# Criss-cross attention: queries and keys of a pair of lines in the two halves of the partitions

**Profile.** How to read it: one execution, slowest core, us unless ns; L and a number is a source line. 1 busy time by engine, 2 the same in 40 slices (tenths; PEclk the granted TensorE clock), 3 DMA queues, 4 the chain that set the end, 5 groups by cost and what they waited for, 6 DMA issues and landing times.

```text
span 518.4 us, 10320 instructions; the slowest of 8 cores (513.1 to 518.4 us)
## 1 busy us (share of the span) xinstructions
PE 496.1 (96%) x3010; PEld 368.2 (71%) x3010; DVE 323.2 (62%) x661; ACT 190.5 (37%) x549; POOL 168.7 (33%) x140
## 2 busy tenths in 40 slices
PE   3999999999999999857999999999999999999997
PEld 2766666666666666526888888888888888888885
DVE  0655555555556666645666677667766677677773
ACT  0533333333333333533344244424442444244410
POOL 1000000000000000261664566466646664666470
PEclk9999999999999999987999999999999999999999
DMA  7999999999999999947274457435643574457222
GB/s 207 325 346 320 315 328 332 328 326 327 329 325 321 325 333 258 317 161 202 88 241 145 161 186 243 141 156 192 245 139 157 193 242 140 157 194 243 83 82 81
DMA packets 26699, 119.68 MB, mean 231 GB/s; under 512 B 3198, under 2 KB 3198, under 8 KB 16542
## 3 DMA queue, kind: packets, MB, share of 16 engines
q1 hardware_dynamic: 26646, 119.03, 69.6%
HBM read 85.39 MB, written 33.55 MB: 229 GB/s over the span
## 4 chain that ended last, share of the span: by engine, by line
PE 92%; DMA 4%; SPq 1%; DVE 1%; issue 1%; ACT 0%; DVEq 0%; ACTq 0%
PE ps_y L757 12%; PE ps_y L869 11%; PE ps_y L871 11%; PE ps_y L870 11%; PE ps_z L817 10%; PE ps_y L764 6%; PE ps_t L825 6%; PE ps_t L859 6%; PE ps_e L787 3%; PE ps_e L783 3%; PE ps_p L803 3%; PE ps_z L844 3%; PE ps_z L843 3%; PE ps_z L842 3%; DMA row_sums<-ost 2%; DMA tiles<-x_rows 1%
## 5 line engine op out<-in xcount | busy, mean ns | idle before, releaser
L389 POOL TENSOR_TENSOR x_lo<-tiles,x_hi 128x512 fp32r<-128x512 f32 x64 | 82.7, 1294 | 117.4 <-ACT x_hi L474 117.4
L869 PE MATMUL ps_y<-wv_hi,t_hi 128*128 128x512 f32 x256 | 105.9, 414 | 0.5 <-DVE t_lo L634 0.5
L871 PE MATMUL ps_y<-wv_hi,t_lo 128*128 128x512 f32 x256 | 100.5, 393 | 0.0
L870 PE MATMUL ps_y<-wv_lo,t_hi 128*128 128x512 f32 x256 | 99.8, 390 | 0.0
L481 ACT ACTIVATE t_hi<-ps_t 128x512 fp32r<-128x512 f32 x64 | 38.1, 595 | 154.9 <-PE ps_t L859 154.7
L395 POOL TENSOR_TENSOR xb<-tiles,gbv 128x512 f32<-128x512 f32 x64 | 82.6, 1292 | 1.2 <-DVE ost L664 1.2
L664 DVE SCALAR_TENSOR_TENSOR ost<-ps_y,scale,xb 128x512 f32<-128x512 f32 x64 | 47.9, 749 | 47.7 <-PE ps_y L871 46.0
L629 DVE COPY x_turned<-ps_t 128x512 f32<-128x512 f32 x32 | 22.1, 691 | 88.5 <-PE ps_t L825 88.5
L401 POOL TENSOR_TENSOR wv_lo<-xb,wv_hi 128x512 fp32r<-128x512 f32 x4 | 5.1, 1300 | 214.9 <-ACT wv_hi L491 214.9
L757 PEld LDWEIGHTS ps_y<-tiles,wqk 128*128 128x128 f32 x256 | 47.0, 194 | 37.7 <-issue 32.5
L757 PE MATMUL ps_y<-tiles,wqk 128*128 128x256 f32 x256 | 65.2, 398 | 8.6 <-DMA tiles<-x_rows 8.6
(11 more groups left out here) (59 smaller groups left out, 676.8 us busy)
## 6 DMA issues: line engine op xcount, KB each, us to landing
tiles<-x_rows SPq DMA_DIRECT2D x31, 1024.0 KB, 15.3
x_lines_in<-x_lines SPq DMA_DIRECT2D x32, 512.0 KB, 14.7
row_sums<-ost SPq DMA_DIRECT2D x64, 256.0 KB, 12.7
tiles<-x_cols SPq DMA_DIRECT2D x16, 1024.0 KB, 8.5
tiles<-row_sums SPq DMA_DIRECT2D x15, 1024.0 KB, 6.5
out<-ost SPq DMA_DIRECT2D x15, 1024.0 KB, 4.8
tiles<-x_rows SPq DMA_DIRECT2D x4, 256.0 KB, 7.3
xb<-w_v SPq DMA_DIRECT2D x1, 1024.0 KB, 16.1
```

Source lines behind the costliest of these rows:

```text
L389: nc.gpsimd.tensor_tensor(x_lo[:, r, :], x_col(c, r), f32(x_hi[:, r, :]), ALU.subtract).then_inc(xcl_ok, 1)
L869: nc.tensor.matmul(bank, t_hi[:, r, l], wv_hi[:, ck, :], start=ck == 0, stop=False)
L870: nc.tensor.matmul(bank, t_hi[:, r, l], wv_lo[:, ck, :], start=False, stop=False)
L871: last = nc.tensor.matmul(bank, t_lo[:, r, l], wv_hi[:, ck, :], start=False, stop=ck == CK - 1)
```

**Timings so far.**

- time, median of 3 runs: 525.09 us (524.76 to 594.61)
- the profiled execution's own time: 519.89 us
- its span, slowest core (fastest core): 518.4 us (513.1)
- PE busy: 496.1 us (96%)
- DVE, ACT, POOL busy: 323.2, 190.5, 168.7 us
- DMA: 119.68 MB, mean 231 GB/s
- chain that ended last: PE 92%, DMA 4%

**Computes.**

```python
# x: (4, 512, 128, 128) f32; Wq, Wk: (64, 512); Wv: (512, 512)
q = einsum('oc,bchw->bohw', Wq, x) + bq
k = einsum('oc,bchw->bohw', Wk, x) + bk
v = einsum('oc,bchw->bohw', Wv, x) + bv
energy_H = einsum('bchw,bciw->bhwi', q, k)      # along the column
energy_H = where(diag, -inf, energy_H)
energy_W = einsum('bchw,bchj->bhwj', q, k)      # along the row
attn = softmax(concatenate([energy_H, energy_W], -1), -1)
out = einsum('bciw,bhwi->bchw', v, attn[..., :128]) \
    + einsum('bchj,bhwj->bchw', v, attn[..., 128:])
return gamma * out + x
```

**Patch.** The queries and keys of a group now stand in one tile, `qk_row`, on all 128 partitions: the first pair of lines in partitions 0 to 63, the second in 64 to 127. In the row stage the four energy matmuls use contraction rows 0:64 or 64:128 by pair and output partitions 0:64 or 64:128 by line of the pair, and write to two PSUM banks by pair. The second bank is `ps_p`, which also takes the transposed exponentials, so the energies wait for its eviction. In the column stage neighbouring columns lie in different halves of the partitions and write to different banks. The copies to `qk_own` are done by GpSimd, and the two projections change places.

```diff
@@ -129,10 +129,8 @@
         x_lo = sb("x_lo", [P, LINES, C], F32R)
         t_hi = sb("t_hi", [P, LINES, C], F32R)
         t_lo = sb("t_lo", [P, LINES, C], F32R)
-        q_row = sb("q_row", [WH, 2, OWN])
-        k_row = sb("k_row", [WH, 2, GP])
-        q_own = sb("q_own", [P, HALF * H])
-        k_own = sb("k_own", [P, HALF * H])
+        qk_row = sb("qk_row", [P, 2, 2 * PAIRS * P])
+        qk_own = sb("qk_own", [P, 2, HALF * H])
         probs = sb("probs", [P, GP])
         pt_row = sb("pt_row", [P, 2, OWN])
         pt_hi = sb("pt_hi", [P, 2, GP], F32R)
@@ -144,7 +142,7 @@
         wv_hi = sb("wv_hi", [P, CK, C], F32R)
         wv_lo = sb("wv_lo", [P, CK, C], F32R)
         gbv = sb("gbv", [P, C])
-        bqk = sb("bqk", [CQ, 2])
+        bqk = sb("bqk", [P, 2])
         gam = sb("gam", [P, 1])
         ident = sb("ident", [P, P])
         mask = sb("mask", [P, GP])
@@ -221,6 +219,17 @@
         ztl_ok = sem("ztl_ok")
         y_mm = sem("y_mm")
         y_ok = sem("y_ok")
+
+        e_bank = [ps_e, ps_p]
+
+        def row_keys(g):
+            return qk_row[:, g.s, 0:PAIRS * P].rearrange("p (s n) -> p s n", s=2)
+
+        def row_queries(g):
+            return qk_row[:, g.s, PAIRS * P:2 * PAIRS * P].rearrange("p (s n) -> p s n", s=2)
+
+        def half_rows(half):
+            return slice(half * CQ, (half + 1) * CQ)
 
         def x_tile(g):
             return tiles[:, g.n % X_RING, :]
@@ -383,6 +392,22 @@
                                     fill=MASK, base=0, pattern=[[0, LINES], [-1, P]],
                                     channel_multiplier=1).then_inc(const_ok, 1)
 
+            def keep_own(g):
+
+                pool.wait_ge(upper_kept, 3 * (g.n + 1))
+                pool.wait_ge(lower_kept, 2 * (g.n + 1))
+                if g.n == 0:
+                    pool.wait_ge(const_ok, 4)
+                new = qk_row[:, g.s, :].rearrange("p (m n) -> p m n", n=P)[:, :, 0:WH]
+                new = new.rearrange("p (k s) (w b) -> p b k s w", k=2, b=2)
+                own = qk_own[:, :, :].rearrange("p k (w s h) -> p h k s w", s=2, h=H // 2)
+                for pair in range(PAIRS):
+                    for odd in range(2):
+
+                        wait(pool, own_ok, g.n * 4 + pair * 2 + odd)
+                        nc.gpsimd.tensor_copy(own[half_rows(odd), g.n * PAIRS + pair],
+                                              new[half_rows(pair), odd]).then_inc(own_ok, 1)
+
             def xc_low(c, r):
 
                 pool.wait_ge(xch_ok, c.line(r + 1))
@@ -401,6 +426,10 @@
                 nc.gpsimd.tensor_tensor(wv_lo[:, ck, :], xb[:, ck, :], f32(wv_hi[:, ck, :]),
                                         ALU.subtract).then_inc(wv_split, 1)
 
+            for g in range(NR):
+                keep_own(row(g))
+
+            pool.wait_ge(own_ok, NR * 4)
             for ck in range(CK):
                 wv_low(ck)
             c0 = group(NR)
@@ -425,12 +454,10 @@
                 act.wait_ge(qk_mm, g.n + 1)
                 wait(act, e_mm, g.n - 1)
                 wait(act, own_ok, (g.n - 1) * 4)
-                nc.scalar.activation(lines(k_row[:, g.s, :])[:, :, 0:WH],
-                                     ps_y[g.s][CQ:P, 0:OWN].rearrange("p (r n) -> p r n", r=LINES),
-                                     ACT.Identity, bias=bqk[:, 1:2]).then_inc(lower_kept, 1)
-                nc.scalar.activation(lines(k_row[:, g.s, :])[:, PAIRS:LINES, WH:P],
-                                     ps_y[g.s][CQ:P, OWN:OWN + PAIRS * WH].rearrange("p (r n) -> p r n", r=PAIRS),
-                                     ACT.Identity, bias=bqk[:, 1:2]).then_inc(lower_kept, 1)
+                for pair in range(PAIRS):
+                    nc.scalar.activation(row_keys(g)[half_rows(pair), :, 0:WH],
+                                         ps_y[g.s][CQ:P, pair * P:(pair + 1) * P].rearrange("p (s n) -> p s n", s=2),
+                                         ACT.Identity, bias=bqk[half_rows(pair), 1:2]).then_inc(lower_kept, 1)
 
             def exps(g):
                 if g.cols:
@@ -445,8 +472,8 @@
                     n, l = g.n * PAIRS + r, slice(r * P, (r + 1) * P)
                     top = both_top[:, r:r + 1] if g.cols else row_top[:, n:n + 1]
                     total = sum_a[:, r:r + 1] if g.cols else row_sum[:, n:n + 1]
-                    energy = masked if g.cols else ps_e
-                    last = nc.scalar.activation(probs[:, l], energy[:, l], ACT.Exp, bias=top, accum_out=total)
+                    energy = masked[:, l] if g.cols else e_bank[r][:, 0:P]
+                    last = nc.scalar.activation(probs[:, l], energy, ACT.Exp, bias=top, accum_out=total)
                 last.then_inc(exp_ok, 1)
 
             def pt_high(g):
@@ -541,39 +568,37 @@
                 dve.wait_ge(qk_mm, g.n + 1)
                 wait(dve, e_mm, g.n - 1)
                 wait(dve, own_ok, (g.n - 1) * 4)
-                nc.vector.tensor_scalar(q_row[:, g.s, :], ps_y[g.s][0:CQ, 0:OWN], bqk[:, 0:1], None,
-                                        ALU.add).then_inc(upper_kept, 1)
-                nc.vector.tensor_scalar(lines(k_row[:, g.s, :])[:, 0:PAIRS, WH:P],
-                                        ps_y[g.s][0:CQ, OWN:OWN + PAIRS * WH].rearrange("p (r n) -> p r n", r=PAIRS),
+                for pair in range(PAIRS):
+                    nc.vector.tensor_scalar(row_queries(g)[half_rows(pair), :, 0:WH],
+                                            ps_y[g.s][0:CQ, pair * P:(pair + 1) * P].rearrange("p (s n) -> p s n", s=2),
+                                            bqk[half_rows(pair), 0:1], None, ALU.add).then_inc(upper_kept, 1)
+
+                dve.wait_ge(lower_kept, 2 * (g.n + 1))
+                nc.vector.tensor_scalar(row_keys(g)[:, :, WH:P],
+                                        ps_y[g.s][:, OWN:OWN + P].rearrange("p (s n) -> p s n", s=2),
                                         bqk[:, 1:2], None, ALU.add).then_inc(upper_kept, 1)
-
-            def keep_own(g):
-
-                dve.wait_ge(upper_kept, 2 * g.n + 1)
-                dve.wait_ge(lower_kept, 2 * g.n + 1)
-                q = q_row[:, g.s, :].rearrange("p (a s w) -> p w s a", a=PAIRS, s=2)
-                k = k_row[:, g.s, :].rearrange("p (a s w) -> p w s a", a=PAIRS, s=2)
-                for own, new in ((q_own, q), (k_own, k)):
-                    for half in range(2):
-                        v = own[half * CQ:(half + 1) * CQ, :].rearrange("p (w s h) -> p w s h", s=2, h=H // 2)
-                        nc.vector.tensor_copy(v[:, :, :, g.pairs],
-                                              new[:, half * HALF:(half + 1) * HALF, :, :]).then_inc(own_ok, 1)
 
             def top_energy(g):
 
                 dve.wait_ge(e_mm, g.u + 1)
                 if not g.cols:
-                    nc.vector.reduce_max(row_top[:, g.pairs], ps_e[:, 0:OWN].rearrange("p (a n) -> p a n", a=PAIRS),
-                                         AX_X, negate=True).then_inc(top_ok, 1)
+                    for pair in range(PAIRS):
+                        n = g.n * PAIRS + pair
+                        last = nc.vector.reduce_max(row_top[:, n:n + 1], e_bank[pair][:, 0:P], AX_X, negate=True)
+                    last.then_inc(top_ok, 1)
                     return
                 if g.n == 0:
 
                     dve.wait_ge(const_ok, 4)
 
                 dve.wait_ge(exp_ok, g.u)
-                nc.vector.tensor_tensor(masked[:, :], ps_e[:, :], mask[:, :], ALU.add).then_inc(masked_ok, 1)
-
-                dve.wait_ge(masked_ok, g.n + 1)
+                for odd in range(2):
+                    nc.vector.tensor_tensor(masked[:, :].rearrange("p (a b n) -> p b a n", b=2, n=P)[:, odd],
+                                            e_bank[odd][:, 0:PAIRS * P].rearrange("p (a n) -> p a n", a=PAIRS),
+                                            mask[:, 0:PAIRS * P].rearrange("p (a n) -> p a n", a=PAIRS),
+                                            ALU.add).then_inc(masked_ok, 1)
+
+                dve.wait_ge(masked_ok, 2 * (g.n + 1))
                 nc.vector.reduce_max(col_top[:, :], lines(masked[:, :]), AX_X, negate=True).then_inc(top_ok, 1)
 
             def joint_top(c):
@@ -688,8 +713,6 @@
                 if now:
                     keep_sums(now, 0)
                     keep_sums(now, 1)
-                if keep:
-                    keep_own(keep)
                 for r in range(LOADED, LINES):
                     if turn and turn.turned(r) % 2 == 1:
                         keep_turned(turn, r)
@@ -744,9 +767,9 @@
             def x_block(g, ck):
                 return x_tile(g)[:, ck * GP:(ck + 1) * GP].rearrange("p (r n) -> p r n", r=LINES)
 
-            def project_own(g):
-
-                wait(pe, upper_kept, 2 * (g.n - 1))
+            def project_other(g):
+
+                wait(pe, upper_kept, 3 * (g.n - 1))
                 wait(pe, lower_kept, 2 * (g.n - 1))
                 for ck in range(CK):
                     if g.n == 0:
```

(40 more changed lines are left out.)

**Outcome.** Faster: a run takes 1.0% less time than it did.

| | before | after |
|---|---|---|
| time, median | 525.0 us | 519.3 us |
| ratio, 95% interval | | 0.9896 (0.9881 to 0.9911) |
| span of the profiled execution, slowest core | 518.4 us | 517.4 us |
| PE busy | 496.1 us | 480.7 us |
| POOL busy | 168.7 us | 219.7 us |

The kernel is 1.0% faster, half of what was forecast. In some executions the cores of one die run at a lower clock and take some per cent longer (one of the four runs of before, 594.61 us), so the ratio here and the times of the experiments are of the runs without that. (Of the earlier trace rows, those of TensorE cover 40 to 180 us and those of VectorE 60 to 180.)

What follows compares the result with a forecast made beforehand. TensorE was taken to bound both stages, with DMA a close second limit in the row stage. From 525.1 us, 8.6 (column stage) and 3 (row stage) were subtracted to give 513.5 us, range 507 to 521.

Steps and rivals of the forecast that it cites:

- tiles in different halves of the contraction rows overlap: Energy matmuls, both stages: row tiles overlap fourfold, 0.58 to 0.3 us; column tiles run in pairs, 1.08 to 0.54 us.
- the column stage gains 8.6 us: Column stage: four 64x128 energy tiles in pairs take 0.54 instead of 1.08 us, 16 times; the gain arrives whole.
- TensorE saves 0.28 us in a row group: Row stage energies: 0.3 instead of 0.58 us in each of 32 groups, 9 us of TensorE.
- the DMA engines would return most of this as waits: Row stage: with DMA engines already full, most TensorE savings return as waits for x lines or the last row-sums store.
- a third of it, 3 us, would be kept: Row stage: of the 9 us TensorE saves, a third is expected to shorten the kernel, 3 us.
- GpSimd's copies and the new waits cost nothing: GpSimd, idle in the row stage, takes VectorE's copies; energies' waits for the shared bank's eviction fall behind longer work.

**Why the prediction was half right.**

Main cause: the 1.0% came from the column stage, and the row stage gave nothing that stands clear of noise, because its DMA engines were already full. With the column half of the change alone the kernel took 516.3 us against 521.3 for the kernel before on the same chip, a ratio of 0.990, which is that of the full change. The full change took 515.2 against 521.2 there (ratio 0.987, interval 0.982 to 0.992), which leaves about 1 us to the row half, within the noise.

- That tiles in different halves of the contraction rows overlap: right. The four column energies went from 1.09 to 0.64 us and the four row energies from 0.58 to 0.38, where 0.54 and 0.30 were expected.
- That the column stage gains 8.6 us, from 1.08 us halved in 16 groups: the mechanism was right and the term too large by 3 us. The pairs save 0.45 us instead of 0.54: in the timeline of the kernel after, the first pair of matmul records still takes 0.2 us before the second one starts, where the others follow after 0.11. A group shortened by 0.39 us (17.30 to 16.91), and one group stayed at 17.3 on every core. The stage, from the first transposition of joined sums to the end, lost 5.7 us.
- That TensorE saves 0.28 us in a row group: it saved 0.51 (6.64 to 6.13 us in groups that wait for nothing). The energies gave 0.20; the projection of the other columns and the transpositions of x fell from 1.02 to 0.87 us each. Those have new neighbours, as the projections changed places, but that was not tried alone. The Trainium skill, TensorEngine Tiling (Array Packing), section Key Properties, says that a change of tiling mode drains the engine, and the new order has fewer changes between half and full width; no run here shows that by itself.
- That the DMA engines would return most of this as waits: right, and not far enough. The step that failed is that a third of it, 3 us, would be kept; a third was a guess, worked out from no row. The changed kernel reached the 27th row group 4.7 us ahead of the one with the column half alone, the last one 0.8 ahead, and the column stage level with it (238.7 and 238.3 us): the same bytes had to pass before. With an eighth of the row stage's DMA left out in both, the changed kernel took 500.8 us and the kernel before 516.4, and a row group 6.14 against 6.64 us. Of a lead of 12.9 us at the 27th group 12.3 then stood at the column stage. That the engines were full showed before: share 1.01, and a load of x lines landed 14 us after its issue though the four pieces of a group could pass in 6.6 us (2 MiB at 318 GB/s). The faster kernel made that queue longer: over the whole execution the median went from 14.7 to 17.5 us.
- That GpSimd's copies and the new waits cost nothing: right for the copies. With every copy made twice the kernel took 515.3 us, against 515.2 with single ones. On VectorE they gave 515.8. Wrong for the waits of the energies for the shared bank, which the prediction put behind work that lasts longer. In the row groups that holds, as groups of 6.14 us have no idle time of TensorE; between the two stages it doesn't. TensorE waits there 0.7, 0.7 and 1.7 us, once each, and with an eighth of the DMA left out the way from the last row sums to the column stage took 11.5 us with the change and 10.3 without. Of the 3 us that were to be kept, these waits alone would have taken about one.

The sum was wrong by two terms: 5.7 us instead of 8.6 in the column stage, and nothing instead of 3 ahead of it. That TensorE saved nearly twice what the row term assumed (0.51 for 0.28 us a group) had no part in the time, since the DMA engines gave none of it back.

**What to carry to other kernels.**

A stage can have its matrix engine busy throughout and its DMA share at 1.0 at once; then a saving of matrix time is worth nothing until bytes are taken away, and the landing time of loads tells it before any change: 14 us where the bytes need 6.6. Here a buffer for x lines comes free with the sums of one group and is needed filled three groups on, so that a load has, by an estimate from the rows, 3 x 6.64 less 1.9 us for the sums, 18 us; at 6.13 us a group it has 16.5, less than the 17.5 that loads then took. The DMA share tells less: with an eighth of the bytes gone it was still 0.97 in the kernel before (60 to 120 us, mean of eight cores), where TensorE waited for no load. Price a gain for each stage on its own, and try the kernel with some bytes left out to see what the saving would be worth. Where a contraction has only 64 rows, neighbours in different halves and different banks overlap, at 1.7x and not 2x here. A bank that a change makes two tasks share is to be followed through the hand-over between stages too, where the work that hid the wait is missing.

**What the runs showed beyond that.**

- The same kernel moved 317.5 GB/s from 60 to 200 us in one profile and 320.9 in another of a later session (means of eight cores), and its row group took 6.70 and 6.49 us. Where TensorE waited for nothing (the row stage as it was before, 6.64 us in all three of its profiles) no such difference shows. Whether the chip or the single execution makes it, no run here tells; a kernel is to be profiled again beside its rival before the difference becomes a theory, as it almost did here about GpSimd.
- GpSimd at half load in 128-element copies with single elements 256 bytes apart (29.5 of 60 us) did not change the DMA rate: 324 GB/s, and 322 with half of them.
- Taking 12.5% of the row stage's bytes from the kernel before saved 5 us though its row groups kept 6.64 us. In the mean of eight cores it saved half of that (spans of 516.9 and 514.4 us): the cores, 4 to 8 us apart in the other runs of the kernel before, then lay within 1.4 us (513.5 to 514.9). That is one run.
- A wait of TensorE can cost more than its length. After one of 2.04 us for a load the granted clock was 0.50 for 3.4 us, and the row group behind it took 7.84 instead of 6.13 us.
